# Two layer 0 pairs of the next batch put ahead of layer 1's pairs, and input loads put ahead of the store

### What does this kernel compute?

```python
def reference(x, ctx, ...):          # x (32,112,256), ctx (32,375,256), float32
    x = x + xattn0(layernorm(x), ctx, Wq, Wk, Wv, Wo, bo)   # 16 heads of 64
    x = x + ffn0(layernorm(x), w1, conv_w, conv_b, w2)      # int8 rows, ternary weights, conv of 3, silu
    x = x + xattn1(layernorm(x), ctx, Wq, Wk, Wv, Wo, ...)  # 16 heads of 16, RMS norm and rotation of q, k
    x = x + ffn1(layernorm(x), w1, b1, w2, b2)              # one scale over the whole batch
    return x

def xattn(x, c):                      # both attentions, per head
    p = softmax(scale * q @ k.T)      # (112, 375) for each of 16 heads
    return concat(p @ v) @ Wo
```

### Which lines change?

The 16 pairs of a pass are now one list: layer 0's pairs 0 and 1 of batch b+1, layer 1's eight pairs of batch b, layer 0's pairs 2 to 7 of batch b+1. The first batch's layer 0 (`OPENING`) and the last batch's layer 1 (`CLOSING`) stand alone as before. Pair 0's scores are issued before the q1 product, its row maximum before the rotation, its exps before the squares of q1; pair 1's follow the transposes of q1. On GpSimd pair 0 comes ahead of the query roots, pair 1 after two of four, and one root ahead of each of the next two pairs. Layer 1's output product goes from `pa` to bank 3 of `ps`, from a tile of its own (`oT1`), after the last kv product of the pass, and all five x3 steps of VectorE stand at the end of the pass. The second FFN 0 product goes to `pt`, two of the v products to other banks. SP waits for the inputs' buffers and issues the loads for batch b+2 before it waits for x3 of batch b to store it. The number of instructions of each kind in a pass is the same.

```diff
+        OPENING, MIDDLE, CLOSING = range(3)
+        def pair_of(i, part):
+            if part == OPENING:
+                return 0, i
+            if part == CLOSING:
+                return 1, i
+            if i < AHEAD:
+                return 0, i
+            return (1, i - AHEAD) if i < AHEAD + PAIRS else (0, i - PAIRS)
...
-            def batch(b, last):
-                if not last:
-                    sp.wait_ge(s["cT_ready"], b * DC + DC)
-                    load_ctx(b + 1)
-                    sp.wait_ge(s["xn0_ready"], b + 1)
-                    sp.wait_ge(s["xbo_ready"], b + 1)
-                    load_x(b + 1)
-                sp.wait_ge(s["x3_ready"], b + 1)
+            next_inputs(1)
+            with sp.Fori(0, B - 2) as b:
+                next_inputs(b + 2)
+                store_rows(b)
+            store_rows(B - 2)
...
# TensorE, ctx_transpose: bank 3 is also the output product's
+                if loop:
+                    pe.wait_ge(s["x3_ready"], k)
...
# TensorE
+            def attention(part, b):
+                count = G if part == MIDDLE else PAIRS
+                for i in range(count):
+                    if i + AHEAD < count:
+                        scores(i + AHEAD, part, b)
+                    if part == MIDDLE and i == 1:
+                        pe.wait_ge(s["v0_sb"], b * 6 + 11)
+                    if i >= 1:
+                        turn(i - 1, part, b)
+                    if i >= 2 and pair_of(i - 2, part)[0] == 0:
+                        values0(i - 2, part, b)
+                    if i >= 3 and pair_of(i - 3, part) in ((1, 0), (1, 2), (1, 4), (1, 6)):
+                        values1(i - 3, part, b)
...
+                if part != CLOSING:
+                    pe.wait_ge(s["exped"], at(count, part, b))
+                    kv1_proj(k, 2)
+                if part == MIDDLE:
+                    wo1_product(b)
+                turn(count - 1, part, b)
...
+                if not last_batch:
+                    pe.wait_ge(s["q0_sb"], b * 2 + 3)
+                    scores(0, MIDDLE, b)
                 pe.wait_ge(s["k1T_sb"], b * DC + DC)
                 pe.wait_ge(s["xn2T_sb"], b + 1)
...
-                    pe.wait_ge(s["v0_sb"], b * 6 + 11)
+                    pe.wait_ge(s["v0_sb"], b * 6 + 10)
                     pe.wait_ge(s["q0_sb"], b * 2 + 4)
+                    scores(1, MIDDLE, b)
+                    pe.wait_ge(s["q1_sq"], b + 1)
                     v0_proj(b + 1, [5])
...
# ScalarE
+                if not last_batch:
+                    exps(0, MIDDLE, b)
                 act.wait_ge(s["q1_ready"], b + 1)
                 act.wait_ge(s["q1_rope"], b + 1)
                 act.activation(qsq, pa[0:T, 0, 0:D], ACT.Square).then_inc(s["q1_sq"], 1)
...
-                exps(0, 1, b)
-                if not last_batch:
+                if not last_batch:
+                    exps(1, MIDDLE, b)
                     v0_copy(b + 1, [5])
...
# VectorE, end of attention
+                if part == MIDDLE:
+                    for n in range(5):
+                        x3_step(n, b)
...
                     q0_copy(b + 1, 1)
+                    row_max(0, MIDDLE, b)
...
                 dve.tensor_tensor(q1b[:], q1b[:], xr[:], ALU.add).then_inc(s["q1_rope"], 1)
+                if not last_batch:
+                    row_sum(0, MIDDLE, b)
...
# GpSimd
                 inverse_root(2, b)
+                if not last_batch:
+                    attention(MIDDLE, b, 0, 1)
                 pool.wait_ge(s["q1_var"], b + 1)
...
-                for n in range(3):
+                for n in range(2):
                     query_root(n)
-                attention(b, 1, pairs=range(0, 1))
+                attention(part, b, 1 if part == MIDDLE else 0, 2)
+                query_root(2)
+                attention(part, b, 2, 3)
                 query_root(3)
-                attention(b, 1, pairs=range(1, PAIRS))
+                attention(part, b, 3, G if part == MIDDLE else PAIRS)
```

More of the change, by code:

```diff
@@ L221, in v0_bank, with at @@
         def v0_bank(i):
-            return pt[0:SK, 1, :] if i == 5 else ps[0:SK, (1, 2, 3, 3, 0)[i], :]
-        def pair_at(p, layer, b):
-            return b * G + (layer * PAIRS + p)
+            return (ps[0:SK, 1, :], ps[0:SK, 2, :], ps[0:SK, 3, :], ps[0:SK, 3, :], pt[0:SK, 1, :], pa[0:SK, 0, :])[i]
+        OPENING, MIDDLE, CLOSING = range(3)
[7 more added lines that the diff above has]
+            return (1, i - AHEAD) if i < AHEAD + PAIRS else (0, i - PAIRS)
+        def at(i, part, b):
+            return i if part == OPENING else b * G + (PAIRS + i)
         @block.sync
@@ L266, in _, with next_inputs, store_rows @@
             load_w(stage[0][:], A["f1w2"].rearrange("(c p) n -> p c n", p=P), "f1w2_in")
-            def batch(b, last):
-                if not last:
-                    sp.wait_ge(s["cT_ready"], b * DC + DC)
-                    load_ctx(b + 1)
-                    sp.wait_ge(s["xn0_ready"], b + 1)
-                    sp.wait_ge(s["xbo_ready"], b + 1)
-                    load_x(b + 1)
-                sp.wait_ge(s["x3_ready"], b + 1)
-                sp.dma_start(x3_dram[b], x3[:]).then_inc(s["x3_out"], 16)
-            with sp.Fori(0, B - 1) as b:
-                batch(b, False)
+            def next_inputs(k):
+                sp.wait_ge(s["cT_ready"], k * DC)
+                load_ctx(k)
+                sp.wait_ge(s["xn0_ready"], k)
+                sp.wait_ge(s["xbo_ready"], k)
+                load_x(k)
+            def store_rows(b):
+                sp.wait_ge(s["x3_ready"], b + 2)
+                sp.dma_start(x3_dram[b], x3[:]).then_inc(s["x3_out"], 16)
+            next_inputs(1)
[3 more added lines that the diff above has]
+            store_rows(B - 2)
             x3_rows = x3_dram.rearrange("b t d -> t b d")
@@ L291, in _ @@
             load_rows(EARLY, B - CH)
-            batch(B - 1, True)
+            store_rows(B - 1)
             sp.wait_ge(s["x3_out"], 16 * B + 16)
@@ L364, in q0_proj, with scores @@
                 last.then_inc(s["q0_ready"], 1)
-            def scores(p, layer, b, first=False):
-                if p >= 2 or (layer == 0 and not first):
-                    pe.wait_ge(s["exped"], pair_at(p - 1, layer, b))
+            def scores(i, part, b):
+                layer, p = pair_of(i, part)
+                if part != OPENING or i >= 2:
+                    pe.wait_ge(s["exped"], at(i - 1, part, b))
                 for n in range(2):
@@ L376, in scores, with turn, values0 @@
                         q, k = q1[r:r + 64, h // 8, h % 4, :], kT1[r:r + 64, h // 8, :]
-                    last = pe.matmul(ps[0:T, 2 * (p % 2) + n, 0:S], q, k, start=True, stop=True)
+                    last = pe.matmul(ps[0:T, 2 * (i % 2) + n, 0:S], q, k, start=True, stop=True)
                 last.then_inc(s["scores"], 1)
-            def turn(p, layer, b, follows=False):
+            def turn(i, part, b):
                 for n in range(2):
-                    pe.wait_ge(s["normed"], 2 * pair_at(p, layer, b) + n + 1)
-                    if p >= 1 or follows:
-                        pe.wait_ge(s["pT_odd" if n else "pT_even"], pair_at(p, layer, b))
+                    pe.wait_ge(s["normed"], 2 * at(i, part, b) + n + 1)
+                    if part != OPENING or i >= 1:
+                        pe.wait_ge(s["pT_odd" if n else "pT_even"], at(i, part, b))
                     for t in range(KT):
                         last = pe.transpose(pt[0:SK, n, t * T:(t + 1) * T],
-                                            prob(p, n)[:, t * SK:(t + 1) * SK], ident[0:T, 0:T])
+                                            prob(i, n)[:, t * SK:(t + 1) * SK], ident[0:T, 0:T])
                     last.then_inc(s["pT"], 1)
-            def values0(p, b):
-                pe.wait_ge(s["pT_even"], pair_at(p + 1, 0, b))
-                pe.wait_ge(s["pT_odd"], pair_at(p + 1, 0, b))
+            def values0(i, part, b):
+                p = pair_of(i, part)[1]
+                pe.wait_ge(s["pT_even"], at(i + 1, part, b))
+                pe.wait_ge(s["pT_odd"], at(i + 1, part, b))
                 for t in range(KT):
@@ L428, in wo1_product @@
                 for c in range(DC):
-                    last = pe.matmul(pa[0:T, 1, 0:D], oT[:, c, :], wo1[:, c, :], start=(c == 0), stop=(c == DC - 1))
+                    last = pe.matmul(ps[0:T, 3, 0:D], oT1[:, c, :], wo1[:, c, :], start=(c == 0), stop=(c == DC - 1))
                 last.then_inc(s["wo1_ready"], 1)
@@ L438, in wo0_product @@
                     last.then_inc(s["wo_ready"], 1)
[L440 to L464, removed]
+            def attention(part, b):
+                count = G if part == MIDDLE else PAIRS
+                for i in range(count):
+                    if part != OPENING and pair_of(i + AHEAD, part) == (1, HT):
+                        pe.wait_ge(s["q1_sb_act"], b + 1)
+                    if i + AHEAD < count:
[4 more added lines that the diff above has]
```

(227 more changed lines are left out.)

38 lines of the change are left out of this document (16 added, 22 removed).

### What did one profiled run look like?

One profiled execution on the slowest core, in us unless ns is written; L12 is line 12 of the kernel. 1 busy time (PEld: TensorE's weight loads), 2 busy tenths in 40 slices (PEclk: granted clock), 3 DMA queues, 4 the chain that ended last, 5 costly groups with the idle time before them and its releaser, 6 DMA issues.

```text
span 2642.9 us, 59390 instructions
## 1 busy us (share of the span) xinstructions
PE 2440.2 (92%) x18926; PEld 1807.0 (68%) x18926; DVE 1683.3 (64%) x4474; ACT 1587.9 (60%) x4337; POOL 1594.1 (60%) x1846
## 2 busy tenths in 40 slices
PE   7999999999999999999999999999999999999577
PEld 5677776667777666777766667777666777766335
DVE  6666665666566666666665666666566666666674
ACT  4665565666556666655665665566566655666444
POOL 2666666666556656666675666667666665665505
PEclk9999999999999999999999999999999999999699
DMA  4000000000000000000000000000000000000201
GB/s 158 7 10 9 9 9 9 9 6 3 9 9 9 9 9 9 0 9 9 9 9 9 9 0 9 9 9 9 9 9 0 9 9 9 9 9 10 50 0 56
DMA packets 34519, 36.95 MB, mean 14 GB/s; under 512 B 2804, under 2 KB 32964, under 8 KB 34500
## 3 DMA queue, kind: packets, MB, share of 16 engines
q1 hardware_dynamic: 34500, 36.71, 4.7%
HBM read 29.36 MB, written 7.34 MB: 14 GB/s over the span
## 4 chain that ended last, share of the span: by engine, by line
POOL 53%; issue 33%; PE 8%; DVE 2%; ACT 1%; POOLq 1%; DMA 0%; DVEq 0%; ACTq 0%; SPq 0%
POOL prob L1371 14%; POOL f1w_room L1371 13%; POOL krs L1394 9%; POOL qrs L1412 4%; POOL room L1386 3%; POOL room L1383 2%; POOL room L1389 2%; POOL st L1360 2%; POOL room L1397 2%; PE ps L377 1%; PE pt L387 1%; PE ps L309 1%; PE ps L623 1%; POOL xbo L1364 1%; POOL st L1359 1%
## 5 line engine op out<-in xcount | busy, mean ns | idle before, releaser
L957 DVE TENSOR_REDUCE nmx<-ps 112x2 f32<-112x750 f32 x512 | 479.9, 937 | 301.7 <-PE ps L377 301.5
L1371 POOL TENSOR_TENSOR prob<-prob,rinv 112x375 f32<-112x375 f32 x512 | 405.0, 813 | 193.3 <-DVE rinv L971 187.8
L1371 POOL TENSOR_TENSOR f1w_room<-f1w_room,rinv 112x375 f32<-112x375 f32 x512 | 403.8, 812 | 100.5 <-DVE rinv L971 94.0
L687 ACT ACTIVATE room<-ps 128x375 f32<-128x375 f32 (+2 forms) x512 | 246.5, 494 | 291.4 <-PE ps L309 291.4
L687 ACT ACTIVATE probT<-pt 125x336 f32<-125x336 f32 x512 | 231.1, 451 | 175.5 <-PE pt L387 172.3
L377 PE MATMUL ps<-kT,q 64*112 64x375 f32 x1024 | 235.7, 549 | 88.9 <-ACT prob L726 54.2
L948 DVE COPY probT<-pt 125x336 f32<-125x336 f32 x512 | 253.7, 495 | 89.6 <-PE pt L387 83.6
L387 PEld LDWEIGHTS pt<-ident,prob 112*125 112x125 f32 x1536 | 202.2, 197 | 137.1 <-issue 72.4
L387 PEld LDWEIGHTS pt<-ident,f1w_room 112*125 112x125 f32 x1536 | 195.5, 189 | 115.3 <-issue 40.5
L1394 POOL TENSOR_TENSOR krs<-krs,nhalf 125x48 f32<-125x48 f32 x32 | 256.9, 8029 | 0.0
L387 PE MATMUL pt<-ident,prob 112*125 112x112 f32 x1536 | 251.3, 300 | 0.0
(11 more groups left out here) (240 smaller groups left out, 5171.9 us busy)
## 6 DMA issues: line engine op xcount, KB each, us to landing
ctok<-in_ctx SPq DMA_DIRECT2D x32, 375.0 KB
xin<-in_x SPq DMA_DIRECT2D x32, 112.0 KB, 5.3
x_rows<-x SPq DMA_DIRECT2D x32, 112.0 KB, 1.9
out<-probT SPq DMA_DIRECT2D x8, 448.0 KB, 3.2
room<-x_rows SPq DMA_DIRECT2D x1, 2576.0 KB, 13.9
stage<-in_f1w SPq DMA_DIRECT2D x2, 1024.0 KB, 5.4
stage<-in_wk SPq DMA_DIRECT2D x1, 1024.0 KB, 8.4
stage<-in_wv SPq DMA_DIRECT2D x1, 1024.0 KB, 10.8
```

The source lines that it names most:

```text
L687: return act.activation(dst, src, ACT.Copy)
L957: top = dve.tensor_reduce(nmx[:, g:g + 2], ps[0:T, i:i + 2, 0:S], AX_X, ALU.max, negate=True)
L1371: pool.tensor_tensor(prob(p, n), prob(p, n), rinv[:, g:g + 1].to_broadcast([T, S]), ALU.mult).then_inc(s["normed"], 1)
```

### How fast was the old version?

| | |
|---|---|
| median of 3 runs | 2646.24 us (2645.09 to 2654.72) |
| the profiled execution | 2644.65 us |
| its span | 2642.9 us |
| PE busy | 2440.2 us (92%) |
| DVE busy | 1683.3 us (64%) |
| ACT busy | 1587.9 us (60%) |
| POOL busy | 1594.1 us (60%) |
| mean granted clock of TensorE | 0.976 |
| one pass of the loop (start of the krs root to the next) | 994.28 to 1070.04, 75.76 us |

### What did the forecast say?

The prediction took TensorE to bound the loop body, but for 3.44 us idle a pass; giving back 1.75 us in each of 31 passes makes 54 us, so 2646 - 54 = 2592 us, range 2552 to 2630.

### Did it help?

The kernel now needs 3.1% less time.

| | before | after |
|---|---|---|
| median | 2649.11 us (2645.09 to 2654.72, 4 runs) | 2568.54 us (2564.8 to 2572.12, 4 runs) |
| ratio | | 0.9694, 95% interval 0.9669 to 0.972 |
| the profiled execution | 2644.65 us | 2572.12 us |
| its span | 2642.9 us | 2570.3 us |
| PE / DVE / ACT / POOL busy | | 2422.9 / 1707.4 / 1591.7 / 1595.2 us |

The account below looks back on a forecast made before the run.

Parts of the forecast that it names:

- What bounds the kernel, and where the hole is: Loop body: TensorE busy 71.91 of 75.76 us, with 3.44 us idle between layer 0's FFN end and layer 1's attention start.
- The delay of the q1 chain, 0.3 to 0.9 us: Before layer 1's pairs: row maximum and exps ahead of rotation and squares make the q1 chain 0.3 to 0.9 us later.
- Four pairs normalised 0.9 us earlier: GpSimd, with two roots between pairs 1 and 3: four pairs normalised about 0.9 us earlier than at 1030.97.
- 1.75 us given back a pass: TensorE's stretch ahead of layer 1's first pairs: 1.75 of the 3.44 us idle is given back each pass.
- 0.85 for values products: TensorE, when four pairs are normalised: some 0.85 us more of the values products already done.
- the output product that I had put at equal cost: Layer 1's output product moves to the end of the loop body at equal cost.
- 54 us in all: Whole loop: 31 passes x 1.75 us = 54 us saved, from 2646 to 2592 us.
- Loads and x3 steps hide at the end of the pass: End of body: five x3 steps fit VectorE's wait for the next context; early loads keep DMA out of the way.
- The rival: End of body: x3 steps and shared bank delay the context; hole moves, grows 1 us net, 2677 us; slower given 0.07.

### Why was the prediction right, and where its sum was short?

The measured outcome, 2649.11 to 2568.54 us, has one cause with two effects. The cause: two layer 0 pairs fill most of the hole ahead of layer 1's first pairs, in which TensorE had idled 3.44 us a pass and now idles 1.38. The effects: a pass takes 73.66 us instead of 75.75, and the clock falls in 4 of 31 passes instead of 12. With the two layer 0 pairs put back behind layer 1's and every other move kept, the kernel took 2652.1 us against 2650.16 before.

- **What bounds the kernel, and where the hole is: right.** I said TensorE is full but for 3.44 us a pass between the end of FFN 0 and layer 1's first pairs. After the change it does the same 71.9 us of work in a pass of 73.66 us instead of 75.75, and 1.38 of the 3.44 us are left.
- **The delay of the q1 chain, 0.3 to 0.9 us: right.** From the start of xn2's transposes to the end of the q1 variance it was 1014.59 to 1019.49, 4.90 us. After, it is 986.06 to 991.46, 5.40 us, so 0.5 more.
- **Four pairs normalised 0.9 us earlier: right.** Measured from the same transposes, the fourth pair ended at 16.38 us before (1030.97) and at 15.44 us after (1001.50), 0.94 earlier.
- **1.75 us given back a pass: the mechanism right, the term too small.** I had added 0.9 us for the fourth pair and 0.85 for values products that TensorE has done by then; a pass gained 2.09 us. When the fourth pair was normalised, TensorE had done 0.62 us of values products before and 1.59 after, 0.97 more. So 1.91 us stand against the 1.75, and where the last 0.2 us come from stays open. The kernels with 0, 1 and 2 pairs ahead say how the gain is shared: an undisturbed pass takes 75.93, 74.42 and 73.66 us. The pairs alone bring 2.27 us, and the other moves, among them the output product that I had put at equal cost, cost 0.18.
- **54 us in all: short, mostly because the sum had no term for the clock.** The 2592 us that I gave were 23 us too many; the range of 2552 to 2630 us held the result. The 31 passes at 2.09 us are 64.8 us, 10.8 more than my sum. The profiled kernel before has 12 passes of 76.86 to 79.87 us, in which the granted clock falls in the last part of the hole, 23.2 us over together; the one after has 4, 7.8 us over. That is another 15.4 us, which the sum put at nothing. The two ends of the profiled run took 7.7 us more; the other 8 us of the 80.6 lie between the profiled executions, 72.5 us apart, and the medians. With 14 unread products in the old hole, and no pass shorter than before, all 12 falls were gone and the time was 2620.98 against 2652.7 us: the falls need TensorE's idling in the hole. The Trainium skill, "TensorE: Matmul & The Clock Gate", section "HAM oscillation — how this bites in real kernels", tells of an array that is throttled to half its clock across a long DMA wait and starts the next piece cold. In the fall to half behind idle time the trace agrees (11.80 us at 0.60 in the mean behind 12.50 us with 3.04 idle), but here the idle time is four waits, the longest 0.89 us.
- **Loads and x3 steps hide at the end of the pass: right, on a thin edge.** VectorE (DVE) ended the five x3 steps (the sums, maximum and moments of layer 1's result) 0.53 us before it could start on the context's low part; before, it idled 2.51 us there:

```profile
1066.33 1.00 DVE L921 TENSOR_TENSOR cT_lo<-ps,cT_hi 128x375 fp32r<-128x375 f32 x2 [2.51 <-ACT cT_hi L687]
1035.78 1.01 DVE L937 TENSOR_TENSOR cT_lo<-ps,cT_hi 128x375 fp32r<-128x375 f32 x2 [0.53 <-ACT cT_hi L707]
```

  The rival was that the bunched x3 steps and the shared score bank move the hole to the end of the pass. It did not come true: outside the old hole TensorE idles 0.40 us a pass, where it was 0.41. The early loads are needed for that: with them put back behind the store, TensorE waited 5.2 us for the context in a pass, passes took 81.0 us and the kernel 2778.41 us. The early loads put alone into the kernel before changed nothing (ratio 1.0003).

What stays open is when the clock falls. Two pairs ahead still show 4 falls where one pair ahead, with more idle time (2.10 against 1.38 us), shows none, so the idle time of the hole, summed, does not decide it. One difference is where the waits lie. Before and after, a wait of 0.9 to 1.0 us begins 29.6 to 29.7 us into a pass, and every fall inside a pass begins behind it. Of the pass after it is the longest wait left:

```profile
996.40 0.89 PE L395 MATMUL ps<-kT,q 64*112 64x375 f32 x4 [0.99 <-ACT f1w_room L746]
```

With one pair ahead the wait of that length (0.90 us) lies at 24.3 us. No run moved this wait alone, so that it is the cause is not shown. Nor is it shown that the 4.5 us more behind the loop belong to the change: there the kernel before with nothing but earlier loads took 200.0 us, and the two compared here 194.9 and 199.4.

### What carries over to other kernels?

When the busiest engine is full but for one stretch of each round, look there for a chain of small dependent steps, and move independent work of the same kind from the next round ahead of it; even one unit of two brought two thirds of the gain (1.51 of 2.27 us a pass). When a kernel's passes are not equal, list their lengths beside the granted clock before summing: the hole costs its own idle time and then a second time in the clock behind it. And when a result moves to the end of a round, look at which DMAs are issued behind it in the same queue.

### What did the runs show of the hardware that was not expected?

- Short idle pieces suffice for a fall. The longest wait of TensorE's matmuls in the hole of the kernel before is 0.89 us, the sum 3.44 us in 16.5; yet in 12 of 31 passes the clock fell in its last part, each fall costing 1.1 to 4.1 us. The same hole caused none in the other passes of the same run.
- The falls are nearly repeatable in number: 12, 10 and 12 in the profiled executions of three kernels with a hole of 3.4 to 3.7 us, and none in the two with it filled by unread products nor in the one with one pair ahead. The Trainium skill, "Perfetto Trace Analysis", section "Matmul Optimizations", advises back-to-back batches of matmuls because the engine scales its power by utilization. By that rule, unread products in the gaps should pay, and with 14 of them the trace agrees: 75.75 us in each pass and a ratio of 0.9884. With 21 they did not pay (ratio 1.0017), since they made each pass 1.09 us longer.
- An unread float32 product of 64 columns is two instructions and took 0.25 us of TensorE, where I had assumed 0.15: five of them started at 945.74 and the scores behind them at 947.00.
